# A fourth half of the semantic scores moved from TensorE to ScalarE and GpSimd, in a two-layer cross-attention kernel

## The chip, the cores and the metric

The kernel runs on one core of a Trainium2 chip. The metric is the device time of one execution in microseconds. Three executions of the kernel before took 814.81 to 814.98 us, median 814.97.

## The reference, cut to what matters

Two layers of cross-attention over 8 items of 256 queries with 160 channels (20 heads of 8) against 512 keys, 77 of text and 435 of image.

```python
scores = einsum('bhqd,bhkd->bhqk', q_h, ip_k_h) * scale          # image keys, each head
text_probs = softmax(einsum('bqc,bkc->bqk', q, k_text) * scale)   # first layer only
sem = einsum('bqc,bnc->bqn', text_probs @ text, ip) * scale
fused = scores + 0.5 * sem[:, None, :, :]        # the same sem for all 20 heads
ip_out = (softmax(fused) * spatial_mask) @ ip_v_h
out = (text_out + ip_out) @ Wout + bout + residual
```

So in the first layer, and only there, each head's scores get one and the same array of semantic scores added before the exponential. The second layer is plain.

## The kernel before, in words

The kernel first prepares all 8 items (keys, queries, values, semantic scores, to about 176 us of the trace). Then it runs 16 items, 8 of the first layer and 8 of the second, each as five groups (g0 to g4) of four heads. The order of every engine's instructions within a group is written out by hand as 16 steps: a table such as EXP_AT says at which step a piece of work stands in its engine's queue. The queues run side by side and wait for each other by semaphores.

A head's scores with keys as rows and queries as columns are 512 keys x 256 queries. A group's four heads make eight *halves* i = 0 to 7 (head i // 2, 256 of the keys each) of 128 x 512 elements. The path of one half:
- *scores i* on TensorE: `by_key`, line 728, two matmuls into one of two PSUM banks (bank i % 2). Before them TensorE waits, in `bank_read`, until half i - 2 has been read out of that bank.
- the semantic scores are added in one of three ways. Halves in ADDED (2, 6, 7): VectorE reads the bank and adds, into `probs` in SBUF (line 1102), *addition i*. Halves in POOLED: ScalarE copies the bank into `probs` (line 940, *copy i*) and GpSimd adds in place (line 530, *addition i*). The rest: TensorE adds them in the bank by two further passes with an identity matrix (line 733), since the array stands split into two parts.
- *exponential i* on ScalarE (line 933), from `probs` or straight from the bank, into `probs`.
- the product with the values, one group later, on TensorE (line 746, into `pv_bank`), copied by ScalarE (line 951), turned on TensorE (line 756), and divided on VectorE (lines 1083 and 1086, `weighed`).

In the layer's other strand, TensorE computes the same scores with queries as rows two groups ahead (`by_query`, line 699), VectorE takes their maxima (lines 1065 and 1073), GpSimd splits the maxima into three bf16 parts (lines 501 to 508), TensorE turns them (`turn_max`, line 769, step 6), ScalarE copies the turned rows (line 946), and a DMA puts them beside the queries for the next group's scores. By these rows the maxima are subtracted in the matmul itself.

The orders in a group of the first layer that matter here:
- TensorE: scores 0 at step 0, 1 at 2, 2 at 4, 3 at 6 with `turn_max`, 4 at 8, 5 at 10, 6 at 12, 7 at 14; products with the values at 5 and 11; the turn of the products at 15.
- ScalarE: copy i at step 2i, ahead of an exponential of the same step; exponentials by EXP_AT; the turned rows at 6, the copy of pv at 11.
- VectorE: additions 2, 6 and 7 at 4, 12 and 14, the maxima between them, at 15 the last maximum and `weighed`.
- GpSimd: at step 0 the join of the weighed values (lines 517 and 520, which waits for `weighed` of VectorE), the split of the maxima, addition 0, and the placing of values (lines 485 and 486); then the other additions, each at step 2i.

Some groups have extra work. In g1 the item before is projected out (TensorE at 9 and 15, ScalarE's two copies to oT, line 957, at 10). In g2 its result is turned and the next layer's queries are computed (TensorE 9 and 15, ScalarE 10 and 15). In g3 GpSimd splits these queries at step 0 behind the placing of the values (lines 576 and 579). In g4 it adds the bias at step 3 (line 570). The first item has none of these but the bias.

Of the kernel before, what the change touches and what calls it, by code (L numbers as in the profile page):

```python
# [39 lines left out]
FUSED = 4  # L40
HALVES = 2 * HG
ADDED = (2, 6, 7)
POOLED = (0, 3, 4)


STEPS = 2 * HALVES
# [3 lines left out]
PE_TURN_O, PE_TURN_VALUES, PE_Q1 = ((9, 9), (15, 12), 15)  # L50
PE_PV = ((5, 5, 11, 11), (2, 2, 10, 10))
PE_OUT = (15, 14)
EXP_AT = ((8, 2, 4, 12, 15, 10, 12, 14), (0, 2, 4, 6, 8, 10, 12, 14))
ACT_TAKE, ACT_COPY, ACT_HI = ((6, 6), (11, 10), 15)
DVE_WEIGH, DVE_FINISH, DVE_REST = ((15, 13), 1, 15)
DVE_MAX = ((2, 4, 7, 8, 9, 9, 14, 15), (3, 7, 10, 14))
# [22 lines left out]
def build(nc, x, xT, ctxT, mask, wk_text, wk_ip, wv_text, wv_ip, wq, wo, bo,  # L79
# [10 lines left out]
    with ExitStack() as ctx:  # L90
# [3 lines left out]
        def sem(name):  # L94
            return ctx.enter_context(nc.semaphore(name))
# [135 lines left out]
        s_added = Signal(sem("s_added"), len(ADDED) * NG)  # L231
        s_pooled = Signal(sem("s_pooled"), len(POOLED) * NG)
        s_copied = Signal(sem("s_copied"), len(POOLED) * NG)
        weighed_ready = Signal(sem("weighed_ready"), NG)
# [14 lines left out]
        pe_signals = [a_ready, m_turned, s_ready, pv_ready, values_ready, o_turned, y_turned, y_mm, q1_mm, products]  # L249
        act_signals = [*([s_copied] if POOLED else []), act_prep, m_row_out, probs_ready, pv_copied, oT_ready, yT_ready, q1_hi]  # L250
        dve_signals = [dve_prep, a_taken, s_added, inv_ready, weighed_ready, y_ready, q1_rest]
        pool_signals = [*([s_pooled] if POOLED else []), split_done, m_split, v_placed, joined, res_biased, q1_split]
        dma_signals = [*ctx_in, *x_in, *unit_stored, sem_q_stored, sem_k32_stored, sem_k_stored, *kq_in, m_row_in, sem_q_in, sem_k_in,
# [30 lines left out]
        def added(g, i, which=ADDED):  # L284

            return len(which) * g + sum(a <= i for a in which)

        def exps(layer, g, i):

            return HALVES * g + sum((EXP_AT[layer][k], k) <= (EXP_AT[layer][i], i) for k in range(HALVES))  # L290

# [174 lines left out]
        def _(pool):  # L466
# [56 lines left out]
            def add_semantic(n, g, i, slot):  # L523

                j, part = divmod(i, 2)
                if g == 0 and i == POOLED[0]:
                    pool.wait_ge(sem_k_in.sem, sem_k_in.at(n, 2))
                pool.wait_ge(s_copied.sem, s_copied.at(n, added(g, i, POOLED)))
                keys = slice(part * 512, (part + 1) * 512)
# [336 lines left out]
        def _(act):  # L866
# [52 lines left out]
            def exponentials(n, layer, g, i):  # L919
                j, part = divmod(i, 2)  # L920
                place = probs[:, (HG * g + j) % RING, part * 512:(part + 1) * 512]
                if layer == 0 and i in POOLED:
                    act.wait_ge(s_pooled.sem, s_pooled.at(n, added(g, i, POOLED)))
                    src = place
                elif layer == 0 and i in ADDED:
                    act.wait_ge(s_added.sem, s_added.at(n, added(g, i)))
                    src = place
                else:
                    act.wait_ge(s_ready.sem, s_ready.at(n, HALVES * g + i + 1))

                    act.wait_ge(pv_ready.sem, pv_ready.at(n, (HG * g + j - RING) // HG + 1))
                    src = by_key_bank[i % 2][:, :]
                act.activation(place, src, ACT.Exp, scale=SCALE).then_inc(probs_ready.sem, 1)  # L933
# [33 lines left out]
            def item(n, layer, slot):  # L967
                edge = isinstance(n, int)
                for g in range(NG):
                    for at in range(STEPS):  # L970
                        if layer == 0 and at % 2 == 0 and at // 2 in POOLED:
                            copy_scores(n, g, at // 2)
                        for i in range(HALVES):
                            if EXP_AT[layer][i] == at:
                                exponentials(n, layer, g, i)
# [238 lines left out]
```

## Time and profile before

| | |
|---|---|
| median of 3 | 814.97 us |
| profiled execution | 813.98 us, span 812.2 us |
| TensorE busy | 765.4 us (94%) |
| VectorE busy | 612.8 us (75%) |
| ScalarE busy | 534.8 us (66%) |
| GpSimd busy | 357.4 us (44%) |
| mean granted TensorE clock | 0.989 of full |

The first layer's items run from about 179 to 523 us. Busy time is the union of an engine's instructions; matmuls are pipelined and their ends are modelled, so TensorE's figure is not its peak. In a dense stream the duration of an instruction is longer than the distance to the next one's start, as they overlap; the prediction goes by the starts.

### The profile page before, as it was taken

The numbers are of one execution on the slowest core, as the hardware profiler recorded it, in microseconds if no ns is written. First come the engines' busy times: TensorE is split into PE (matmuls) and PEld (weight loads), VectorE is DVE, ScalarE is ACT, GpSimd is POOL, SyncE is SP. The second block draws the span as 40 slices with busy tenths as digits, with TensorE's granted clock in tenths as the row PEclk, the third lists the DMA queues.
The fourth block names the chain that finished last, engine by engine and source line by source line (L and its number), as shares of the span: only waits on it lengthen the run. The fifth ranks groups of instructions, "written<-read, shape, count | busy, mean of one in ns | idle before, by whom it ended". The sixth has DMA issues, their size and how long they took to land.

```text
span 812.2 us, 18625 instructions
## 1 busy us (share of the span) xinstructions
PE 765.4 (94%) x5872; PEld 418.0 (51%) x5872; DVE 612.8 (75%) x1569; ACT 534.8 (66%) x1139; POOL 357.4 (44%) x829
## 2 busy tenths in 40 slices
PE   5999999859999999999999999899999999999996
PEld 4667667514455455545454545454544545455453
DVE  5444454469989888989989898878788887878871
ACT  2444434318788788787877788767676677766764
POOL 1222222226676676776767675723233232322321
PEclk9999999969999999999999999999999999999999
DMA  8999999973243525344435341324232232332311
GB/s 233 345 316 308 307 297 334 320 255 105 78 129 93 153 67 163 86 124 122 112 107 143 102 123 53 102 74 127 68 93 77 69 91 71 91 90 75 90 30 29
DMA packets 94348, 114.80 MB, mean 141 GB/s; under 512 B 8349, under 2 KB 73885, under 8 KB 94237
## 3 DMA queue, kind: packets, MB, share of 16 engines
q1 hardware_dynamic: 94260, 113.72, 46.6%
q8 instruction: 44, 0.72, 0.4%
q14 instruction: 44, 0.35, 0.1%
HBM read 59.80 MB, written 49.96 MB: 135 GB/s over the span
## 4 chain that ended last, share of the span: by engine, by line
PE 44%; issue 24%; POOL 11%; DVE 9%; ACT 6%; SPq 3%; DMA 1%; POOLq 0%; DVEq 0%; ACTq 0%
PE pv_bank L746 15%; PE by_key L728 12%; PE by_query L699 8%; ACT probs L933 5%; DVE fused L1073 4%; POOL probs L474 3%; POOL probs L530 2%; PE by_key L733 2%; PE pv_bank L756 2%; SPq L343 1%; DVE mx L1065 1%; PE misc L792 1%; DVE probs L1102 1%; PE misc L783 1%; DVE weighed L1086 1%
## 5 line engine op out<-in xcount | busy, mean ns | idle before, releaser
L933 ACT ACTIVATE probs<-by_key 128x512 f32<-128x512 f32 x400 | 219.1, 588 | 57.9 <-PE by_key L728 49.0
L728 PE MATMUL by_key<-qs,ks 120*128 120x256 bf16 x1280 | 230.7, 276 | 16.4 <-DMA qs<-mrow 5.8
L699 PE MATMUL by_query<-ks,qs 96*128 96x512 bf16 x640 | 211.6, 386 | 7.6 <-DVE mx L1073 6.9
L933 ACT ACTIVATE probs<-probs 128x512 f32<-128x512 f32 x240 | 142.0, 623 | 53.4 <-DVE probs L1102 43.3
L728 PEld LDWEIGHTS by_key<-qs,ks 120*128 120x128 bf16 x1280 | 95.2, 98 | 153.8 <-issue 73.9
L746 PE MATMUL pv_bank<-probs,vtile 128*32 128x256 f32 x2560 | 171.1, 385 | 0.8 <-ACT probs L933 0.8
L1076 DVE TENSOR_REDUCE mx<-by_query 128x2 f32<-128x870 f32 x160 | 169.0, 1056 | 0.0
L517 POOL TENSOR_TENSOR weighed<-weighed,mask_sb 128x64 f32<-128x64 f32 x80 | 23.4, 292 | 246.1 <-DVE weighed L1086 246.1
L1065 DVE TENSOR_REDUCE mx<-by_query 128x2 f32<-128x154 f32 x320 | 100.7, 315 | 25.9 <-PE by_query L699 21.7
L746 PEld LDWEIGHTS pv_bank<-probs,vtile 128*32 128x32 f32 x2560 | 67.1, 109 | 85.9 <-issue 32.7
L1073 DVE CUSTOM_DVE_ANT_0 fused<-by_query,ctx_sb 128x435 bf16<-128x435 f32 x160 | 92.0, 605 | 0.0
L474 POOL TENSOR_TENSOR probs<-probs 128x512 bf16<-128x512 f32 x32 | 37.0, 1155 | 123.9 <-DVE probs L1029 123.9
L1073 DVE CUSTOM_DVE_ANT_0 fused<-by_query,sem_q 128x435 bf16<-128x435 f32 x144 | 82.8, 605 | 0.0
L699 PEld LDWEIGHTS by_query<-ks,qs 96*128 96x128 bf16 x640 | 60.1, 98 | 37.3 <-DVE mx L1073 16.6
L530 POOL TENSOR_TENSOR probs<-probs,sem_k 128x512 f32<-128x512 f32 x60 | 75.6, 1273 | 6.0 <-ACT probs L940 5.9
L530 POOL TENSOR_TENSOR probs<-probs,wv_sb 128x512 f32<-128x512 f32 x60 | 75.7, 1276 | 0.0
L940 ACT ACTIVATE probs<-by_key 128x512 f32<-128x512 f32 x120 | 69.5, 579 | 8.5 <-PE by_key L728 8.4
L1025 DVE TENSOR_TENSOR probs<-by_query,probs 128x512 f32<-128x512 f32 x32 | 22.1, 691 | 66.0 <-ACT probs L878 55.9
L951 ACT ACTIVATE sums<-pv_bank 128x256 f32<-128x256 f32 x80 | 30.7, 384 | 42.2 <-PE pv_bank L746 42.1
L733 PE MATMUL by_key<-sem_k,id_r 128*128 128x512 f32 x160 | 57.5, 440 | 0.0
L1102 DVE TENSOR_TENSOR probs<-by_key,wv_sb 128x512 f32<-128x512 f32 x60 | 39.5, 687 | 15.9 <-PE by_key L728 15.7
L1083 DVE RECIPROCAL inv<-pv_bank 128x16 f32<-128x16 f32 x80 | 20.4, 255 | 41.0 <-PE pv_bank L756 41.0
(117 smaller groups left out, 942.7 us busy)
## 6 DMA issues: line engine op xcount, KB each, us to landing
ks<-k_stack SPq DMA_DIRECT2D x80, 288.0 KB
k_stack<-probs SPq DMA_DIRECT2D x48, 384.0 KB, 4.7
qs<-q_stack SPq DMA_DIRECT2D x80, 144.0 KB
sem_k_dram<-probs SPq DMA_DIRECT2D x16, 512.0 KB, 4.6
sem_k<-sem_k_dram SPq DMA_DIRECT2D x12, 512.0 KB, 4.9
k_stack<-probs SPq DMA_DIRECT2D x48, 96.0 KB, 3.5
q_stack<-probs SPq DMA_DIRECT2D x24, 192.0 KB, 2.2
q_stack<-q_parts SPq DMA_DIRECT2D x24, 192.0 KB, 3.2
```

The lines of the kernel that those rows point to most:

```text
L474: pool.tensor_tensor(parts[u][:, 2, :], rest[u], parts[u][:, 1, :], ALU.subtract).then_inc(split_done.sem, 1)
L530: pool.tensor_tensor(probs[:, (HG * g + j) % RING, keys], probs[:, (HG * g + j) % RING, keys], sem_k32[slot][:, keys], ALU.add).then_inc(s ...
L699: mm = pe.matmul(by_query_bank[j % 2][:, t, :], qs[0:MROW, g, j, t * P:(t + 1) * P], ks[0:MROW, g, j, :], start=True, stop=True)
L728: mm = pe.matmul(o[:, c * S:(c + 1) * S], ks[0:KROWS, g, j, k * P:(k + 1) * P], qs[0:KROWS, g, j, :], start=(not here or c == 0), stop=not ...
L733: mm = pe.matmul(o[:, :], id_r[:, :], sem_k[slot][:, p, :], start=False, stop=(p == 1), skip_group_check=True)
L746: mm = pe.matmul(pv_bank[VW * j:VW * (j + 1), 0:S], vtile[:, g, c, j, :], probs[:, (HG * g + j) % RING, c * S:(c + 1) * S], start=(c == 0) ...
L933: act.activation(place, src, ACT.Exp, scale=SCALE).then_inc(probs_ready.sem, 1)
L940: act.activation(probs[:, (HG * g + j) % RING, part * 512:(part + 1) * 512], by_key_bank[i % 2][:, :], ACT.Copy).then_inc(s_copied.sem, 1)
L1065: dve.tensor_reduce(mx[:, g, :, 0, j], scores[:, :, 0:T], AX, ALU.max)
L1073: last = dve.tensor_tensor_reduce(discard[:, f0:f0 + L - T], scores[:, t, T:L], sem_q[slot][:, t, :], 1.0, -3.0e38, ALU.add, ALU.max, mx[: ...
L1076: last = dve.tensor_reduce(mx[:, g, :, 1, j], scores[:, :, T:L], AX, ALU.max)
L1102: dve.tensor_tensor(probs[:, (HG * g + j) % RING, keys], by_key_bank[i % 2][:, :], sem_k32[slot][:, keys], ALU.add).then_inc(s_added.sem, 1)
```

## The change

Half 1 joins the halves in POOLED: its scores are copied by ScalarE (at step 2, where its exponential stood), GpSimd adds the semantic scores in place, and the two passes of line 733 for it go; half 5 alone keeps them. EXP_AT moves the exponentials of the first layer: 0 from step 8 to 7, 1 from 2 to 9, 2 from 4 to 5, 6 from 12 to 13. The waits follow from the same tables: scores 3 wait for copy 1 in place of exponential 1, and exponential 1 for addition 1.

```diff
-POOLED = (0, 3, 4)
+POOLED = (0, 1, 3, 4)
...
-EXP_AT = ((8, 2, 4, 12, 15, 10, 12, 14), (0, 2, 4, 6, 8, 10, 12, 14))
+EXP_AT = ((7, 9, 5, 12, 15, 10, 13, 14), (0, 2, 4, 6, 8, 10, 12, 14))
```

So ScalarE's order in a group was: copy 0, exp 1, exp 2, copy 3, rows, copy 4, exp 0, exp 5, pv, exp 3, exp 6, exp 7, exp 4. It is now: copy 0, copy 1, exp 2, copy 3, rows, exp 0, copy 4, exp 1, exp 5, pv, exp 3, exp 6, exp 7, exp 4. GpSimd's was: join, split, addition 0, placing, [queries in g3], [bias in g4], addition 3, addition 4. It is now: join, split, addition 0, placing, [queries in g3], addition 1, [bias in g4], addition 3, addition 4.

## Rows read from the trace of the kernel before

**Rows 1.** The windows view, one item: busy us (and instructions) by engine, clock, DMA.

```profile
344.65:387.79 43.14, 41.26 (x348) 21.92 (x344) 38.71 (x128) 34.27 (x71) 29.93 (x60) 1.00 0.41 117
```

**Rows 2.** The waits of the same stretch: total us, times, longest us.

```profile
POOL weighed L517 <- DVE weighed L1086: 11.1, 5, 3.2
PEld misc L769 <- POOL mpart L508: 0.9, 3, 0.4
```

**Rows 3.** Timeline of GpSimd, its additions: start us, us, engine, line, operation, count.

```profile
344.65 1.27 POOL L530 TENSOR_TENSOR probs<-probs,wv_sb 128x512 f32<-128x512 f32 x1
...
353.03 1.27 POOL L530 TENSOR_TENSOR probs<-probs,sem_k 128x512 f32<-128x512 f32 x1
...
354.64 2.51 POOL L530 TENSOR_TENSOR probs<-probs,sem_k 128x512 f32<-128x512 f32 x2
...
361.09 1.27 POOL L530 TENSOR_TENSOR probs<-probs,sem_k 128x512 f32<-128x512 f32 x1
...
369.84 1.26 POOL L530 TENSOR_TENSOR probs<-probs,sem_k 128x512 f32<-128x512 f32 x1
...
378.88 1.27 POOL L530 TENSOR_TENSOR probs<-probs,sem_k 128x512 f32<-128x512 f32 x1
...
382.30 2.51 POOL L530 TENSOR_TENSOR probs<-probs,sem_k 128x512 f32<-128x512 f32 x2
...
387.79 1.27 POOL L530 TENSOR_TENSOR probs<-probs,sem_k 128x512 f32<-128x512 f32 x1
```

**Rows 4.** Timeline of TensorE's matmuls, g0 (scores 1 to 7) and a turn in g2.

```profile
349.48 0.38 PE L728 MATMUL by_key<-qs,ks 120*128 120x256 bf16 x2
...
350.17 0.89 PE L699 MATMUL by_query<-ks,qs 96*128 96x512 bf16 x2
351.14 0.39 PE L728 MATMUL by_key<-qs,ks 120*128 120x256 bf16 x2
...
352.69 0.39 PE L728 MATMUL by_key<-qs,ks 120*128 120x256 bf16 x2
353.12 0.28 PE L769 MATMUL misc<-id_b,mpart 128*128 128x128 bf16 x2
...
355.69 0.39 PE L728 MATMUL by_key<-qs,ks 120*128 120x256 bf16 x2
...
356.13 0.38 PE L728 MATMUL by_key<-qs,ks 120*128 120x256 bf16 x2
...
369.94 0.29 PE L769 MATMUL misc<-id_b,mpart 128*128 128x128 bf16 x2
```

**Rows 5.** Timeline of VectorE: additions 6 and 7, then `weighed`.

```profile
356.12 1.29 DVE L1102 TENSOR_TENSOR probs<-by_key,sem_k 128x512 f32<-128x512 f32 x2 [0.47 <-PE by_key L728]
...
358.97 0.29 DVE L1086 TENSOR_TENSOR weighed<-pv_bank,inv 128x128 f32<-128x128 f32 x1
```

**Rows 6.** Timeline of ScalarE in g0, g1 and g3.

```profile
350.51 0.57 ACT L940 ACTIVATE probs<-by_key 128x512 f32<-128x512 f32 x1
...
354.35 0.61 ACT L933 ACTIVATE probs<-probs 128x512 f32<-128x512 f32 x1
354.87 0.58 ACT L933 ACTIVATE probs<-by_key 128x512 f32<-128x512 f32 x1
...
363.96 0.62 ACT L957 ACTIVATE oT<-misc 128x256 f32<-128x256 f32 x2
364.49 0.38 ACT L951 ACTIVATE sums<-pv_bank 128x256 f32<-128x256 f32 x1
364.77 2.49 ACT L933 ACTIVATE probs<-probs 128x512 f32<-128x512 f32 x4
...
383.61 2.19 ACT L933 ACTIVATE probs<-probs 128x512 f32<-128x512 f32 x4 [0.71 <-POOL probs L530]
```

**Rows 7.** An early gap of TensorE (timeline), and the window behind it.

```profile
165.78 0.61 PE L699 MATMUL by_query<-ks,qs 96*128 96x512 bf16 x2 [2.58 <-DVE mx L1073]
...
166.00:170.00 4.00, 2.57 (x7) 0.38 (x6) 4.00 (x16) 0.00 (x0) 0.20 (x1) 0.67 1.00 305
```

## The prediction

> **What bounds the kernel now.** I read the windows view first, over one whole item of the first layer [rows 1]: in 43.14 us TensorE is busy for 41.26, VectorE for 38.71, ScalarE for 34.27, GpSimd for 29.93. That looks like a TensorE bound, and the change takes two passes from TensorE. But the ends of matmuls are modelled, so I read the waits next [rows 2]: TensorE's load for the turn of the maxima (line 769) waits for GpSimd's split in 3 of 5 groups, and GpSimd itself idles 11.1 us an item, always for VectorE's `weighed`. An engine that is late though it has spare time sits in a loop. The timelines of the four engines give the loop.
>
> Names: a group is one of the five steps g0 to g4 of an item. A is the start of GpSimd's addition for half 0, T the start of the maxima's turn on TensorE; the groups here have A = 344.65 (g4), 353.03 (g0), 361.09 (g1), 369.84 (g2), 378.88 (g3), 387.79 (g4 again) [rows 3], so the periods are 8.38, 8.06, 8.75, 9.04, 8.91, in sum 43.14. The g0 group, step by step:
> - A 353.03; T 353.12, held by the end of the split, .09 behind A [rows 3, 4].
> - TensorE then works through to scores 6 at 355.69, T + 2.57, and scores 7 at 356.13, T + 3.01 [rows 4].
> - VectorE adds half 6 at 356.12, .43 after scores 6 began; the two additions take 1.29, so that for half 7 (the last .69) starts at 356.72 [rows 5]. `weighed` starts at 358.97, 2.25 later, with no idle row between.
> - GpSimd's join and split, and the next A at 361.09, 2.12 after `weighed` [rows 3, 5].
> So the next A comes (addition 7) + 4.37, and the period is 3.69 + 4.37 = 8.06. The scores of half 1 and their two passes lie between the next scores 0 and the next turn, ahead of the turn's wait: they are not on this loop.
>
> **The change part by part.**
> *Two passes removed, 40 times.* Scores 1 start at 349.48 and the next matmul at 350.17 [rows 4]: .69 for what costs .22 without passes (scores 6 and one by-query matmul take 356.13 - 355.69 = .44 together). That is .47 a group, 18.8 in all. It falls in slack: the next scores 2 wait for copy 0, whose bank is released .63 after its start (350.51 to 351.14) [rows 4, 6], and then the turn waits for the split. In g0 the gain is 0; I take 0 in all groups, and .47 is the other end.
>
> *A copy where exponential 1 was.* Both are one slot on ScalarE at the same place (copy 1 directly behind copy 0). It needs no passes, so it can only be earlier, and bank 1 is released no later. Cost 0; cover: the idle time before exponential 2, which waits for VectorE.
>
> *One more addition on GpSimd, and exponential 1 behind it.* On GpSimd the order is: addition 0, placing the values, and (in g3) the two instructions that split the next layer's queries; only then the new addition 1. Additions follow each other in 1.25 and the next one starts at A + 1.61 (353.03 to 354.64) [rows 3]. ScalarE can exponentiate 1.31 after an addition started (382.30 to 383.61) [rows 3, 6]. So exponential 1, now at step 9, cannot start before A + 2.92. In g0 of before, exponential 0 starts at 354.35 (A + 1.32) and exponential 5 .52 later, at A + 1.84 [rows 6].
>
> What is queued behind the new wait: ScalarE holds exponential 5 (step 10) behind exponential 1. Exponential 5 is what frees PSUM bank 1 for scores 7. So exponential 5 is at A + 2.92 + .52 = A + 3.44, scores 7 at + .63 = A + 4.07 (before A + 3.10), addition 7 at + .43 = A + 4.50 (before A + 3.69), and the next A at + 4.37 = **A + 8.87**. Every link is an order on one queue or a wait of the program, so 8.87 is a floor for every group, and the two-pass saving is nowhere in it. Exponential 0 now stands ahead of copy 4: copy 4 at A + 1.83, bank 0 free at A + 2.46, and scores 6 want it at T + 2.57 = A + 2.66. That is hidden with .20 to spare.
>
> Group by group:
> - g0: 8.87 - 8.06 = .81.
> - g1: 8.87 - 8.75 = .12 (it was TensorE's own extra work that made it long; this hides the rest).
> - g2: paced by TensorE from T, so it shifts with T. In g1 ScalarE now runs: exponential 5 at A + 3.44, + .52, the two copies of oT .53 (363.96 to 364.49), the copy of pv .28 (to 364.77), four exponentials 2.19 [rows 6], copy 0 at A + 6.96, scores 2 at A + 7.59. From scores 2 to the turn TensorE needs 352.69 + .22 - 351.14 = 1.77 [rows 4], so T of g2 is A + 9.36, .49 behind g2's own A where it was .10 behind (369.94 against 369.84) [rows 3, 4]: + .39.
> - g3: from A to the second addition 3.42 (378.88 to 382.30) and not 1.61 [rows 3], the 1.81 being the query split that the new addition stands behind: the floor is 8.87 + 1.81 = 10.68, against 8.91: + 1.77.
> - g4: 8.87 - 8.38 = .49. Its bias addition stands behind the new addition and delays only additions 3 and 4.
> In sum .81 + .12 + .39 + 1.77 + .49 = 3.58 an item. Seven items have all extras: 25.1. The first has no extras: its first two groups fill the pipeline (0), three cost .81: 2.4. Together 27.5.
>
> The profiled execution took 813.98 (span 812.2 and 1.8 around it), .99 under the median 814.97. 813.98 + 27.5 = 841.5, and on the scale of the medians **842.5**.
>
> Unseen before is only how the new additions and exponentials fit between the others. Low end: g2 nothing, first item nothing: 3.19 x 7 = 22.3, 837.3; and .1 less in each of 35 groups, should a slot be shorter: 834. High end: ScalarE's chain (exponential 5, then .52 + .28 + 2.19 to copy 0, .63 + 1.77 to the turn) gives T = A + 8.83 in a plain group, .13 from the loop's 8.96. If it is the later one by .4 in each of 35 groups, 14 more: 856. I take the loop, since its links are measured in steady groups.
>
> One rule of the Trainium skill has another price for the added instruction: "GPSIMD Engine Reference", section 3.1, gives about 2.6 cycles an element at 1.2 GHz for an operation of two inputs and calls the engine the wrong one for plain elementwise work. By it, 512 elements would take an estimated 1.11 us, where the trace has 1.27; the loop would be .16 shorter in 38 groups, and the time 836.5.
>
> **The rivals.**
> *TensorE is the bound* (faster). For it: 41.26 of 43.14 busy. Then each group gives back the .47: 814.97 - 18.8 = 796. Against: the loop of 8.06 explains g0 to .01 without the passes, and exponential 5 stands behind exponential 1 in any case. It would need exponential 1 never to be waited for.
> *Hidden* (no change). GpSimd has 11.1 us idle an item and the new additions take 5 x 1.25 = 6.3; ScalarE has 8.9 idle. If exponential 5 found scores 7 late anyway, the time stays at 815. Against: bank 1 is wanted at A + 3.1 in g0.
> *The clock falls* (slower than forecast). In g3 scores 7 now start at A + 1.61 + 1.81 + 1.31 + .52 + .63 = A + 5.88, while TensorE is through with scores 6 at about A + 3.5: a gap of 2.4. Early in this trace a gap of 2.58, with short ones behind it, is followed by a stretch at a mean granted clock of .67, on its way from 2.4 to 1.2 GHz [rows 7]. If that happens once in each of 7 items, TensorE's part from scores 2 to the turn (1.77) doubles and so does a third of the 2.57 from there to scores 6: 2.6 an item, 18 in all, 861. Against: the stretches around that early gap were thin too, here they are dense. The Trainium skill's page "TensorE: Matmul & The Clock Gate", section "Why this matters for your kernels", warns of idle gaps between bursts of matmuls for this reason.
> The range ends below this one.
>
> **How the numbers follow.** The forecast has .82; the clock .07; TensorE as the bound .05; hidden .03; slower by less than the range's low end .03. The range 833 to 857 takes in both ends above and leaves the others out. What can be told from no change is about 0.2%, 1.6 us. Faster .05, same .03, slower .92.
>
> **What would show it.** In the changed kernel's trace: periods between additions 0 of 8.9 in g0, g1 and g4, near 9.4 in g2, near 10.7 in g3; ScalarE idle before exponential 1, released by GpSimd's addition, about .5 and more in each group; TensorE waiting for ScalarE's exponential ahead of scores 7, some .6 in plain groups and 2 in g3; VectorE's idle time between additions 6 and 7, which stood back to back. The forecast is wrong if additions 6 and 7 stay back to back, if scores 7 don't wait, or if the period of g3 stays near 9.

## The result

The changed kernel takes 846.95 us (median of 4 runs, 843.52 to 849.54) against 814.98 before (4 runs): a ratio of 1.0385, 95% interval [1.0368, 1.0402]. It is slower by 32 us. The profiled execution took 848.34, 34.4 more than that of before (813.98). The four executions of the changed kernel rank by their mean granted clock, from 843.52 at .987 to 849.54 at .974; the profiled one has .978.

The page of the changed kernel, busy time by engine and the granted clock in 40 slices:

```profile
PE 763.4 (90%) x5792; PEld 408.2 (48%) x5792; DVE 614.6 (73%) x1569; ACT 552.0 (65%) x1179; POOL 407.6 (48%) x869
...
PEclk9999999879999999999999999999999999999999
```

The windows view of its second item (columns as in [rows 1]):

```profile
225.46:272.12 46.66, 39.98 (x340) 20.04 (x334) 38.98 (x128) 36.28 (x76) 36.19 (x65) 1.00 0.37 109
```

That item's waits (engine and what it waited with, what released it: idle us, times, the longest):

```profile
POOL weighed L517 <- DVE weighed L1086: 8.4, 5, 1.9
DVE probs L1102 <- PE by_key L728: 6.2, 8, 1.5
...
ACT probs L933 <- POOL probs L530: 5.0, 8, 1.7
...
PE by_key L728 <- ACT probs L933: 2.9, 4, 1.6
```

And one line of the waits view of the kernel before, for the stretch of [rows 2]:

```profile
ACT probs L933 <- POOL probs L530: 1.0, 2, 0.7
```

The item is 46.66 long where it was 43.14 [rows 1], though TensorE is busy 1.3 us less in it. GpSimd still idles 8.4 us for VectorE, where it idled 11.1 [rows 2]. ScalarE's wait for GpSimd's additions has grown from 1.0 to 5.0, and TensorE's wait for ScalarE's exponential is new.

The steps of the new loop, in g0 of that item (timelines of GpSimd, TensorE, ScalarE and VectorE; columns as in [rows 3]):

```profile
225.46 1.28 POOL L530 TENSOR_TENSOR probs<-probs,wv_sb 128x512 f32<-128x512 f32 x1
227.08 3.77 POOL L530 TENSOR_TENSOR probs<-probs,wv_sb 128x512 f32<-128x512 f32 x3
234.40 1.27 POOL L530 TENSOR_TENSOR probs<-probs,wv_sb 128x512 f32<-128x512 f32 x1
...
226.02 0.28 PE L769 MATMUL misc<-id_b,mpart 128*128 128x128 bf16 x2
...
229.59 0.39 PE L728 MATMUL by_key<-qs,ks 120*128 120x256 bf16 x2 [0.23 <-ACT probs L933]
...
228.41 0.63 ACT L933 ACTIVATE probs<-probs 128x512 f32<-128x512 f32 x1 [0.34 <-POOL probs L530]
228.95 0.58 ACT L933 ACTIVATE probs<-by_key 128x512 f32<-128x512 f32 x1
...
229.18 1.53 DVE L1102 TENSOR_TENSOR probs<-by_key,wv_sb 128x512 f32<-128x512 f32 x2 [0.65 <-PE by_key L728]
232.26 0.29 DVE L1086 TENSOR_TENSOR weighed<-pv_bank,inv 128x128 f32<-128x128 f32 x1
```

A = 225.46. Addition 1 starts at A + 1.62, exponential 1 at A + 2.95, exponential 5 at A + 3.49, scores 7 at A + 4.13, `weighed` at A + 6.80, the next A at + 8.94. VectorE's two additions took 1.29 back to back [rows 5]; the pair now takes 1.53, as the second, waiting for scores 7, starts .24 later.

In g3, where the query split stands ahead of addition 1, the same links are longer:

```profile
252.48 1.28 POOL L530 TENSOR_TENSOR probs<-probs,wv_sb 128x512 f32<-128x512 f32 x1
...
255.92 3.73 POOL L530 TENSOR_TENSOR probs<-probs,wv_sb 128x512 f32<-128x512 f32 x3
263.19 1.27 POOL L530 TENSOR_TENSOR probs<-probs,wv_sb 128x512 f32<-128x512 f32 x1
...
257.21 0.63 ACT L933 ACTIVATE probs<-probs 128x512 f32<-128x512 f32 x1 [1.65 <-POOL probs L530]
...
258.38 0.39 PE L728 MATMUL by_key<-qs,ks 120*128 120x256 bf16 x2 [1.62 <-ACT probs L933]
```

And what was not in the forecast: from the fourth item on, each g0 is 9.95 to 10.15 long and not 8.94. These are the additions 0 that bound such a g0 (the fifth item's), and TensorE's product with the values at its head, 1.76 for 1.07 (timeline):

```profile
366.62 1.27 POOL L530 TENSOR_TENSOR probs<-probs,sem_k 128x512 f32<-128x512 f32 x1
...
376.77 1.27 POOL L530 TENSOR_TENSOR probs<-probs,sem_k 128x512 f32<-128x512 f32 x1
...
365.95 1.76 PE L746 MATMUL pv_bank<-probs,vtile 128*32 128x256 f32 x16
```

The windows view at that place; the value behind the five engines' pairs, .55 and .60, is the mean granted clock, as a share of full speed, so most of this stretch ran at 1.2 GHz:

```profile
366.00:368.00 2.00, 2.00 (x19) 0.82 (x19) 2.00 (x7) 0.63 (x1) 1.75 (x6) 0.55 0.01 2
368.00:370.00 2.00, 2.00 (x11) 1.25 (x9) 0.63 (x3) 1.71 (x4) 2.00 (x4) 0.60 0.00 0
```

The clock falls a sixth time where the second layer begins. The first two joins behind the last A of the first layer (timeline of GpSimd) and the windows view between them:

```profile
556.10 0.29 POOL L517 TENSOR_TENSOR weighed<-weighed,mask_sb 128x64 f32<-128x64 f32 x1 [0.88 <-DVE weighed L1086]
...
564.39 0.29 POOL L517 TENSOR_TENSOR weighed<-weighed,mask_sb 128x64 f32<-128x64 f32 x1 [6.09 <-DVE weighed L1086]
...
557.00:561.00 4.00, 4.00 (x29) 2.00 (x29) 1.74 (x4) 1.65 (x4) 1.04 (x5) 0.57 0.03 8
```

### The profile page after: what moved, and what is told of

Same layout as the page of the kernel before. It is cut to its first block, busy times and chain, and to the rows that moved or that the text cites. A ratio compares the mean times of both kernels' runs of the same rounds, so it can differ in the third digit from the quotient of the medians.

```text
span 846.6 us, 18545 instructions
## 1 busy us (share of the span) xinstructions
PE 763.4 (90%) x5792; PEld 408.2 (48%) x5792; DVE 614.6 (73%) x1569; ACT 552.0 (65%) x1179; POOL 407.6 (48%) x869
## 4 chain that ended last, share of the span: by engine, by line
PE 38%; issue 23%; POOL 19%; ACT 7%; DVE 7%; SPq 3%; DMA 1%; POOLq 0%; DVEq 0%; ACTq 0%
PE pv_bank L746 13%; PE by_key L728 12%; POOL probs L530 8%; PE by_query L699 7%; ACT probs L933 6%; DVE fused L1073 3%; POOL probs L474 3%; PE pv_bank L756 2%; PE misc L792 2%; DMA qs<-mrow 1%; DVE weighed L1086 1%; DVE mx L1065 1%; POOL q_parts L579 1%; POOL o_sb L520 1%; POOL weighed L517 1%
## 5 line engine op out<-in xcount | busy, mean ns | idle before, releaser
L728 PE MATMUL by_key<-qs,ks 120*128 120x256 bf16 x1280 | 233.3, 279 | 37.7 <-ACT probs L933 23.9
L699 PE MATMUL by_query<-ks,qs 96*128 96x512 bf16 x640 | 213.9, 390 | 20.6 <-DVE mx L1073 19.9
L933 ACT ACTIVATE probs<-by_key 128x512 f32<-128x512 f32 x360 | 195.4, 588 | 50.2 <-PE by_key L728 50.2
L933 ACT ACTIVATE probs<-probs 128x512 f32<-128x512 f32 x280 | 163.8, 623 | 78.9 <-DVE probs L1102 42.5
L746 PE MATMUL pv_bank<-probs,vtile 128*32 128x256 f32 x2560 | 175.5, 393 | 0.8 <-ACT probs L933 0.8
L530 POOL TENSOR_TENSOR probs<-probs,sem_k 128x512 f32<-128x512 f32 x80 | 100.5, 1275 | 2.2 <-ACT probs L940 2.2
L530 POOL TENSOR_TENSOR probs<-probs,wv_sb 128x512 f32<-128x512 f32 x80 | 100.6, 1278 | 0.1
L940 ACT ACTIVATE probs<-by_key 128x512 f32<-128x512 f32 x160 | 89.2, 582 | 11.5 <-PE by_key L728 11.1
L699 PEld LDWEIGHTS by_query<-ks,qs 96*128 96x128 bf16 x640 | 62.5, 99 | 42.9 <-DVE mx L1073 32.0
L1102 DVE TENSOR_TENSOR probs<-by_key,sem_k 128x512 f32<-128x512 f32 x60 | 40.8, 689 | 24.5 <-PE by_key L728 22.9
```

Of the source, the lines that this page charges most:

```text
L530: pool.tensor_tensor(probs[:, (HG * g + j) % RING, keys], probs[:, (HG * g + j) % RING, keys], sem_k32[slot][:, keys], ALU.add).then_inc(s ...
L699: mm = pe.matmul(by_query_bank[j % 2][:, t, :], qs[0:MROW, g, j, t * P:(t + 1) * P], ks[0:MROW, g, j, :], start=True, stop=True)
L728: mm = pe.matmul(o[:, c * S:(c + 1) * S], ks[0:KROWS, g, j, k * P:(k + 1) * P], qs[0:KROWS, g, j, :], start=(not here or c == 0), stop=not ...
L746: mm = pe.matmul(pv_bank[VW * j:VW * (j + 1), 0:S], vtile[:, g, c, j, :], probs[:, (HG * g + j) % RING, c * S:(c + 1) * S], start=(c == 0) ...
L940: act.activation(probs[:, (HG * g + j) % RING, part * 512:(part + 1) * 512], by_key_bank[i % 2][:, :], ACT.Copy).then_inc(s_copied.sem, 1)
L1102: dve.tensor_tensor(probs[:, (HG * g + j) % RING, keys], by_key_bank[i % 2][:, :], sem_k32[slot][:, keys], ALU.add).then_inc(s_added.sem, 1)
```

## The experiments

The theory: one loop through the four engines sets each group's period, and the change lengthens it through the order of ScalarE's queue (exponential 5 behind exponential 1). Rivals: the mere amount of work on GpSimd and ScalarE; TensorE as the bound; the clock.

This table stands for all runs. Periods are the distances between GpSimd's additions 0 in one item without a fall of the clock, each from the timeline of that run's profile. "Falls" is the number of first-layer groups that are 1.0 to 1.8 longer than their like in other items of the same run, the granted clock being at 1.2 GHz in part of them.

| kernel | g0 | g1 | g2 | g3 | g4 | item | falls | median us | ratio to before, 95% |
|---|---|---|---|---|---|---|---|---|---|
| before | 8.06 | 8.75 | 9.04 | 8.91 | 8.37 | 43.13 | 0 | 814.98 | 1 |
| changed | 8.94 | 8.99 | 9.09 | 10.71 | 8.93 | 46.66 | 5 | 846.95 | 1.0385 [1.0368, 1.0402] |
| x1 no passes | 8.07 | 8.75 | 9.05 | 8.71 | 8.57 | 43.15 | 2 | 818.47 | 1.0048 [1.0025, 1.0071] |
| x2 exp 5 first | 8.06 | 9.46 | 9.05 | 8.93 | 9.58 | 45.08 | 3 | 836.63 | 1.0273 [1.0250, 1.0296] |
| x3 query split late | 8.92 | 8.99 | 9.08 | 9.06 | 8.93 | 44.98 | 2 | 833.97 | 1.0238 [1.0221, 1.0255] |
| x4 both | 9.53 | 8.74 | 9.06 | 8.93 | 8.06 | 44.32 | 2 | 828.25 | 1.0177 [1.0155, 1.0200] |
| x7 and bias late | 8.74 | 8.82 | 9.05 | 8.94 | 8.07 | 43.62 | 0 | 819.52 | 1.0065 [1.0038, 1.0093] |
| x8 order alone | 8.07 | 8.74 | 9.05 | 8.90 | 8.37 | 43.13 | 0 | 816.10 | 1.0007 [0.9998, 1.0016] |
| x5 filled gaps | 8.93 | 9.00 | 9.07 | 10.72 | 8.92 | 46.64 | 0 | 843.76 | 1.0382 [1.0343, 1.0420] |
| x6 swap 3 and 5 | 7.89 | 8.69 | 8.92 | 8.79 | 8.48 | 42.77 | 0 | 811.82 | 0.9957 [0.9941, 0.9972] |
| x9 swap, step 9 | 8.39 | 8.69 | 8.92 | 8.83 | 9.32 | 44.15 | 1 | 824.47 | 1.0102 [1.0083, 1.0122] |
| x10 swap, no passes | 7.86 | 8.71 | 8.59 | 8.58 | 8.71 | 42.45 | 4 | 817.37 | 1.0022 [1.0013, 1.0032] |
| x11 swap, bias last | 7.89 | 8.70 | 8.91 | 8.83 | 8.45 | 42.78 | 0 | 812.66 | 0.9974 [0.9965, 0.9984] |
| x12 swap, both last | 7.88 | 8.74 | 8.91 | 8.85 | 7.85 | 42.23 | 0 | 806.17 | 0.9894 [0.9879, 0.9909] |

**x1: the passes taken away and nothing added.** This kernel leaves the semantic scores out of half 1.

```diff
# the kernel before
-                if here:
+                if here and i != 1:      # half 1: the matmuls close the bank themselves
                     for p in range(2):
                         mm = pe.matmul(o[:, :], id_r[:, :], sem_k[slot][:, p, :], ...
```

> The kernel before, in which the semantic scores are left out of half 1 of the first layer: its two TensorE passes are gone and nothing takes their place. Loop theory: in groups g0 and g4 the loop through VectorE and GpSimd (8.06) has no pass on it, so nothing is gained there; only the three groups that TensorE paces before (g1, g2, g3) can give back up to .47 each: at most 3 x .47 x 8 = 11 us, so 803 to 814. TensorE-bound theory: .47 in all 40 groups, 796.

Nothing is gained over an item: g3 gives .20 and g4 takes it back. What the change removes from TensorE was worth 0 here. The time, 818.47, even lies above the expected 803 to 814, since TensorE now idles in front of its waits and the clock falls in two groups. At one of them TensorE waited twice and then ran the next product at half speed (timeline of TensorE):

```profile
298.42 0.39 PE L699 MATMUL by_query<-ks,qs 96*128 96x512 bf16 x1 [0.67 <-DVE mx L1073]
299.51 0.52 PE L728 MATMUL by_key<-qs,ks 120*128 120x256 bf16 x2 [0.70 <-ACT probs L940]
...
300.39 1.94 PE L746 MATMUL pv_bank<-probs,vtile 128*32 128x256 f32 x16
```

The windows view around them, with the granted clock at .58:

```profile
299.00:303.00 4.00, 3.49 (x24) 1.46 (x25) 3.19 (x11) 1.67 (x4) 3.58 (x10) 0.58 0.04 11
```

**x8: the new order of exponentials 0, 2 and 6 without the moved half.**

```diff
# the kernel before
-EXP_AT = ((8, 2, 4, 12, 15, 10, 12, 14), ...
+EXP_AT = ((7, 2, 5, 12, 15, 10, 13, 14), ...
```

> The kernel before with only the new order of exponentials 0, 2 and 6 (steps 7, 5, 13), half 1 still on TensorE with its exponential at step 2. Loop theory: copy 4 stands behind exponential 0 with .2 to spare, nothing else waits: 815 to 816. Rival, that the new order and not the moved half costs the time: well above 820.

No difference in any group. The cost lies with half 1.

**x2: exponential 5 ahead of exponential 1.**

```diff
# the changed kernel
-EXP_AT = ((7, 9, 5, 12, 15, 10, 13, 14), ...
+EXP_AT = ((7, 10, 5, 12, 15, 9, 13, 14), ...
```

> The changed kernel with exponential 5 put ahead of exponential 1 on ScalarE (steps 9 and 10 exchanged), all work unchanged. Loop theory: scores 7 no longer wait for addition 1, additions 6 and 7 stand back to back again, and what is left is ScalarE's later copy 0 (about A + 6.3 and not A + 5.4): periods near 8.3 in plain groups, g3 near 9.2; 822 to 832. Rival, that GpSimd's and ScalarE's extra work as such is what costs: no difference, 843 to 850.

With every engine's work the same, 10 of the 32 us are back: g0 is at 8.06 again and g3 at 8.93, and VectorE's two additions are back to back (its timeline, g0 of the third item):

```profile
273.67 1.29 DVE L1102 TENSOR_TENSOR probs<-by_key,sem_k 128x512 f32<-128x512 f32 x2 [0.47 <-PE by_key L728]
```

So it was the order, not the amount, that made these two long. The kernel as a whole misses the range by 5 us: g1 (9.46) and g4 (9.58) are longer than forecast, and the clock falls in three of the g4. In both the turn comes late, .59 behind A in that item's g1 and 1.53 behind it in g4, for .10 and .30 in the kernel before: copy 0, which starts the way to the turn, is held up in the group ahead, g0 and g3. The copies to oT are not the reason for g1, as x4 has them at the same place and g1 at 8.74. For g3 the reason is the query split in front of its additions, as x4 shows: with the split moved and the bias left where it was, g4 is at 8.06.

**x3: the query split of g3 behind addition 4. x4: both edits.**

```diff
# the changed kernel
-POOL_JOIN, POOL_SPLIT, POOL_PLACE, POOL_Q1 = ((0, 0), (0, 0), (0, 3), (0, 0))
+POOL_JOIN, POOL_SPLIT, POOL_PLACE, POOL_Q1 = ((0, 0), (0, 0), (0, 3), (9, 9))
```

> The changed kernel with the query split of g3 on GpSimd moved from step 0 (ahead of addition 1) to step 9 (behind addition 4). Loop theory: the 1.8 of g3 goes, its period falls from 10.7 to about 8.9 to 9.1, 12 us in 7 items; the gap of 2 us ahead of scores 7 in g3 goes with it, and if that gap is what brings the clock down in g0 of five items, another 5 to 6: about 829. Rival, that the clock falls for another reason: 835 and a mean clock as low as in the changed kernel. Rival, that the split's place doesn't matter: 847.

> Both of the last two edits together in the changed kernel. Loop theory: plain groups near 8.3, g3 near 8.6 to 9.0: 815 to 823, still not under the kernel before, as ScalarE's copy 0 stands later by one slot. Rival, that the exponential's place and the split's place each hide the other's gain: as the better of the two alone, 826 to 829.

In x3 g3 goes from 10.71 to 9.06, 1.65 of the split's 1.8, and all others stay on the loop of 8.9 to 9.1; the time is 5 us above the 829 expected. The long gap ahead of scores 7 in g3 is gone too, but two of the five falls of the clock are left, both in a g0. One is in the third item (timeline of GpSimd, windows view):

```profile
269.64 1.27 POOL L530 TENSOR_TENSOR probs<-probs,sem_k 128x512 f32<-128x512 f32 x1
...
279.77 1.27 POOL L530 TENSOR_TENSOR probs<-probs,sem_k 128x512 f32<-128x512 f32 x1
...
269.00:273.00 4.00, 4.00 (x28) 2.12 (x28) 2.79 (x10) 2.49 (x6) 3.75 (x8) 0.57 0.02 4
```

What is left ahead of it are waits of .67, .85, .67 and .75 in g3 and g4. So g3's long gap is not needed for a fall; with it there were five, without it two, in one profile each.

x4 has g1 to g4 within .02 of the kernel before or under it and one long group, g0 at 9.53 behind g4's bias. It misses its range by 5 us, for that group and for two falls of the clock, both in a g0.

**x7: also the bias of g4 at step 9.**

```diff
# x4
-PE_YT, ACT_YT, POOL_BIAS, ACT_OT = (9, 10, 3, 10)
+PE_YT, ACT_YT, POOL_BIAS, ACT_OT = (9, 10, 9, 10)
```

> The changed kernel with exponential 5 ahead of exponential 1, the query split at step 9 and also the bias addition of g4 at step 9. Before this edit the one long group left is g0 (9.56 for 8.07), behind the bias. Loop theory: the bias no longer delays additions 3 and 4, ScalarE's copy 0 comes .8 earlier, g0 returns to 8.1 to 8.5: 7 to 11 us less, 817 to 821. Rival, that g0 is long for the clock alone: 825.

g0 falls by .79, about the bias's own .86, to 8.74 and not to the 8.1 to 8.5 expected. With three orders put right, 27 of the 32 us are back, and the fourth half on GpSimd still costs .6%. The turn in g0 is now .59 behind A, where it was .10: ScalarE's copy 0 comes one slot later.

**x5: the clock.** TensorE's idle time ahead of scores 7 is filled with matmuls whose results nobody reads.

```diff
# the changed kernel, TensorE's queue at step 13
+    if layer == 0 and g >= 3 and at == 13:
+        pe.wait_ge(m_row_out.sem, m_row_out.at(n, g + 2))
+        for _ in range(8 if g == 3 else 4):
+            pe.matmul(misc[:, :], id_b[:, :], ks[:, g, 0, :], start=True, stop=True)
```

> The changed kernel with idle time of TensorE ahead of scores 7 filled: eight bf16 matmuls of 512 columns into the unused bank in g3 and four in g4 of the first layer, whose results nobody reads. They add 12 x .21 = 2.6 us of TensorE work an item and nothing to the loop. Clock theory: the extra 1.2 in g0 of five items is the clock at 1.2 GHz after the gaps; with them filled it stays at 2.4 GHz, all g0 periods are 8.9, and the time is 5 to 6 us less: about 841. Rival, that the late g0 has another cause and TensorE's work is the matter: no difference or slower, 847 to 850.

The granted clock at the place shown above is 1.00, and all g0 are at 8.91 to 8.93 (windows view of x5):

```profile
366.00:368.00 2.00, 1.99 (x26) 0.96 (x19) 2.00 (x7) 1.49 (x4) 1.92 (x6) 1.00 0.00 0
368.00:370.00 2.00, 2.00 (x23) 0.92 (x21) 1.45 (x7) 1.68 (x4) 2.00 (x3) 1.00 0.14 31
```

Work was added to TensorE and the profiled execution is 6.3 us shorter (842.09), although g3 of the first item, which has no query split and so no gap of that size to fill, is .7 longer. The sixth fall is gone as well; the first two joins behind the last A of the first layer (timeline of GpSimd) and the windows view between them:

```profile
551.59 0.29 POOL L517 TENSOR_TENSOR weighed<-weighed,mask_sb 128x64 f32<-128x64 f32 x1 [1.04 <-DVE weighed L1090]
...
558.46 0.29 POOL L517 TENSOR_TENSOR weighed<-weighed,mask_sb 128x64 f32<-128x64 f32 x1 [4.69 <-DVE weighed L1090]
...
552.00:556.00 4.00, 3.90 (x40) 1.78 (x42) 2.80 (x5) 2.88 (x7) 1.45 (x7) 1.00 0.11 30
```

On the medians, 843.76 against 846.95, the intervals of the two ratios overlap. Three of the four executions took 842.09 to 844.34 at mean granted clocks of .990 to .985; the fourth, without a profile, took 851.85 at .974, so in that one the filling did not hold the clock. The traces show the effect and the medians alone would not. The edit fills gaps in g3 and in g4 and does not tell them apart.

**x6: the passes of another half.** If half 1's passes are in slack, half 5's are not: they stand between the turn and scores 6, on the loop. Half 3's would stand ahead of the turn.

```diff
# the kernel before
-POOLED = (0, 3, 4)
+POOLED = (0, 4, 5)
...
-EXP_AT = ((8, 2, 4, 12, 15, 10, 12, 14), ...
+EXP_AT = ((8, 2, 4, 6, 12, 15, 12, 14), ...
```

> The kernel before with halves 3 and 5 exchanged: half 5 goes the way over ScalarE and GpSimd (POOLED 0, 4, 5), half 3 gets the two passes on TensorE, exponential 3 at step 6 and exponentials 4 and 5 at 12 and 15. The amount of work on every engine is that of the kernel before. Loop theory: the passes of half 5 stand between the turn and scores 6 and so on the loop; half 3's stand ahead of the turn, in its slack. The loop falls from 8.06 by up to .47; with ScalarE's chain (copy 0 at about A + 5.0, scores 2 at 5.6, the turn at 7.85) about 7.7: .3 to .4 in 40 groups, 12 to 16 us, 799 to 803. Rival, that it is the amount of work on each engine that sets the time: 815.

Faster by .4% with the same work on every engine, but about a quarter of the 12 to 16 us expected: .17 in g0, .05 to .13 in g1 to g3, and g4 longer by .1. The loop's .47 is gone, and another chain stands just behind, ScalarE's: copy 0, then scores 2 .64 later, then the turn 2.24 later, the passes of half 3 being in that stretch. Scores 0 also wait for the DMA of the turned rows, which is 4.05 behind the turn at 351.72, but the period doesn't hang on it: in the item before, where that wait is .32, g0 is as long, 7.88. From x6's timelines of ScalarE and TensorE:

```profile
355.77 0.39 PE L728 MATMUL by_key<-qs,ks 120*128 120x256 bf16 x2 [0.61 <-DMA qs<-mrow]
...
356.72 0.57 ACT L940 ACTIVATE probs<-by_key 128x512 f32<-128x512 f32 x1
...
357.36 0.39 PE L728 MATMUL by_key<-qs,ks 120*128 120x256 bf16 x2
...
359.60 0.28 PE L769 MATMUL misc<-id_b,mpart 128*128 128x128 bf16 x2
```

**x10: x6 and no passes in half 1.** The edit of x1 on x6; like x1 it leaves the semantic scores out of half 1.

> The kernel with halves 3 and 5 exchanged, and the semantic scores left out of half 1, whose two TensorE passes are gone: the same edit that gained nothing on the kernel before. If after the exchange TensorE's own sum holds g0 to g3 (7.88, 8.69, 8.92, 8.83), the .47 is now worth its price there, down to VectorE's floor of 7.6 in g0: .3 in g0 and .4 in the three others, 1.5 an item, 12 us: about 800. Rival, that the passes of half 1 lie in slack still: 812.

Neither expectation holds. The passes are worth .33 in g2, so there they were no longer in slack; g3's .21 is taken back by g4 (8.71 for 8.48), as in x1, and g0 and g1 give nothing. In g0 it is ScalarE's chain again (timelines of ScalarE and TensorE in x10): copy 0, then scores 2 .63 later, then the turn 2.25 later.

```profile
356.17 0.57 ACT L940 ACTIVATE probs<-by_key 128x512 f32<-128x512 f32 x1
...
356.80 0.39 PE L728 MATMUL by_key<-qs,ks 120*128 120x256 bf16 x2
...
359.05 0.28 PE L769 MATMUL misc<-id_b,mpart 128*128 128x128 bf16 x2
```

The fall of the clock takes more than the passes give: four of the g4 are about 10.2 for 8.7, and the time is 5.6 us above x6's.

**x9, x11, x12: GpSimd's extra work behind its additions, on x6.** x9 has query split and bias at step 9, x11 the bias at 11, x12 both at 11.

```diff
# x6, for x12
-POOL_JOIN, POOL_SPLIT, POOL_PLACE, POOL_Q1 = ((0, 0), (0, 0), (0, 3), (0, 0))
-PE_YT, ACT_YT, POOL_BIAS, ACT_OT = (9, 10, 3, 10)
+POOL_JOIN, POOL_SPLIT, POOL_PLACE, POOL_Q1 = ((0, 0), (0, 0), (0, 3), (11, 11))
+PE_YT, ACT_YT, POOL_BIAS, ACT_OT = (9, 10, 11, 10)
```

> The kernel with halves 3 and 5 exchanged, and GpSimd's query split (g3) and bias addition (g4) at step 9, behind the three additions. Loop theory: in g3 and g4 the exponentials of halves 4 and 5 no longer wait 1.8 and .8 for GpSimd's extra work, so that ScalarE's next copy 0 and the turn behind it come earlier; g4 could fall from 8.46 to about 8.0, g3 by .1 to .3: 3 to 5 us less than the exchange alone, 807 to 809. Rival, that TensorE's own sum holds g3 and g4 already: 812.

> The kernel with halves 3 and 5 exchanged and only the bias addition of g4 moved, to step 11, which is behind addition 5 (at step 9 it stood ahead of it). Loop theory: in g4 additions 4 and 5 come .84 earlier, so exponential 5 and copy 0 do, and the turn of the next g0 no longer lags: g4 8.46 to about 8.1; 2 to 3 us less than the exchange alone: 808 to 810. Rival, that GpSimd's place of the bias doesn't matter in g4: 812.

> As the last, with the query split of g3 at step 11 too, behind addition 5. Loop theory: exponentials 4 and 5 of g3 come 1.8 earlier, but the join of the next group then waits for GpSimd, .3 to .7 late; g4 and g0 decide: 806 to 811. Rival, that the late join costs more than the exponentials give: above 812.

x9 was placed wrongly: in x6 the additions stand at steps 0, 8 and 10, so step 9 is between additions 4 and 5, not behind all three. At step 0 the split runs in part while GpSimd would wait for copy 4; at step 9 it runs behind addition 4, and in g3 addition 5 starts 5.87 behind A for 4.67 in x6. So exponential 5 comes later and g4 is at 9.32: some 12 us more than x6, the same fault as the change's. x11 changes nothing: g4 stays at 8.45, and the time, 812.66, is the rival's 812 and not 808 to 810. x12 takes g4 to 7.85, and the kernel to 806.17, in its range of 806 to 811 and 1.1% under the kernel before: g4 was held by the lateness it had from g3's exponentials, behind the query split, not by the bias. The turn in g4 is .27 behind A for .86 in x6. Its GpSimd, g3 to the next g0:

```profile
374.63 1.28 POOL L530 TENSOR_TENSOR probs<-probs,sem_k 128x512 f32<-128x512 f32 x1
377.48 2.50 POOL L530 TENSOR_TENSOR probs<-probs,sem_k 128x512 f32<-128x512 f32 x2 [1.17 <-ACT probs L940]
380.62 1.15 POOL L579 TENSOR_TENSOR q_parts<-q_rest,q_parts 128x512 bf16<-128x512 f32 x1
383.48 1.27 POOL L530 TENSOR_TENSOR probs<-probs,sem_k 128x512 f32<-128x512 f32 x1
...
391.33 1.27 POOL L530 TENSOR_TENSOR probs<-probs,wv_sb 128x512 f32<-128x512 f32 x1
```

## Why the prediction was right, and where it was off

The direction, the mechanism and the range (833 to 857) held. By its steps:

- *The passes are in slack, 0 and not 18.8.* Right, and shown by x1 on the kernel before. It is no property of the passes: with halves 3 and 5 exchanged, the same two were worth .33 in g2 (x10).
- *Addition 1 behind placing, exponential 5 behind exponential 1, scores 7 behind exponential 5, additions 6 and 7 apart.* Right link by link: A + 1.62, 2.95, 3.49, 4.13 for 1.61, 2.92, 3.44, 4.07. x2 shows that the order is the cause in g0 and g3. The period is 8.94 for 8.87, the .07 lying in links that are each .01 or .02 longer. Two signs came out smaller than foretold: in g0 ScalarE idles .34 before exponential 1 (forecast .5 and more) and TensorE .23 ahead of scores 7 (forecast some .6).
- *g0, g1, g4 at 8.87, g3 at 10.68.* Measured 8.94, 8.99, 8.93, 10.71. x3 shows the query split's part in g3, 1.65 of its 1.8.
- *g2 at 9.43.* Wrong by .34: 9.09. The step that failed is the turn .49 behind A at the end of g1. The sum let copy 0 start when the four exponentials ended, 2.19 behind their start; it starts 2.07 behind it. And g1 itself came out .12 longer than its floor. So the turn is only .23 behind A (243.39); from the turn to scores 7 TensorE took 3.89 for 3.99. In g2, then, TensorE gets to scores 7 without a wait, and additions 6 and 7 stand back to back. The timelines of ScalarE and TensorE around that turn:

```profile
239.15 2.17 ACT L933 ACTIVATE probs<-probs 128x512 f32<-128x512 f32 x4
241.22 1.05 ACT L940 ACTIVATE probs<-by_key 128x512 f32<-128x512 f32 x2
...
243.62 0.28 PE L769 MATMUL misc<-id_b,mpart 128*128 128x128 bf16 x2
...
247.51 0.38 PE L728 MATMUL by_key<-qs,ks 120*128 120x256 bf16 x2
```

- *The clock.* Given .07 as a rival, with a price of 2.6 in 7 items, and left out of the sum. It was the term most undersized: in the profile the clock fell in five g0, for 1.0 to 1.2 each by their periods, 5.9 together, and once more where the layers meet, 1.4. That TensorE's gaps bring it about is shown by x5. The rival named the one behind g3's scores 6 alone (1.99 between their by-query matmul and scores 7, forecast 2.4), and that was too narrow, as two falls are left in x3, where this gap is gone. It was treated as all or nothing beside the sum, when 7.3 of its 18 came. The Trainium skill's page "TensorE: Matmul & The Clock Gate", section "Why this matters for your kernels", names idle gaps between bursts of matmuls as the risk; here the traces agree that idle time was the cause, with no single gap above 2.0 in the first layer's items.
- *The crossing into the second layer* was in no term. The first two joins behind the last A of the first layer were 6.35 apart (524.00 to 530.35) and are 8.29 apart (556.10 to 564.39): 1.9 us, once. In x5, where the clock doesn't fall there, they are 6.87 apart (551.59 to 558.46). So some 1.4 of it is the clock again, and .5 is left, whose cause stays open.

Against the 27.5 forecast, the profile has 34.4: 7.3 more for the clock, .5 for the rest of the crossing, 2.5 less in g2 of seven items. The remainder of 1.6 is a difference and not measured by itself: groups .03 to .12 longer than forecast in seven items give some 1.9, and smaller terms of both signs stand at the start, in the first two items and at the end.

That the median fell 4.5 from the forecast and well inside the range is in part luck: the clock's 7.3, which the sum had at nothing, is partly offset by g2, and the range had room for it only because its high end allowed 14 us for ScalarE's chain, which did not come.

The price of the addition by the Trainium skill's page "GPSIMD Engine Reference", section 3.1 (an estimated 1.11 us), is not what the trace shows: additions follow each other in 1.25 here too (3.77 for three), and 836.5 would have been too low. The Trainium skill's advice on that page against GpSimd for plain elementwise work pointed the right way, but the size of the loss came from elsewhere: in x7 the same additions cost .6% with less urgent work behind them, in the changed kernel 3.8%.

## What to carry to other kernels

When engines feed each other in fixed queues, look for the loop first and price an edit by which of its links lie on it: two equal pieces of work on the same engine were worth 0 (half 1's passes, x1) and up to .17 a group (half 5's, exchanged for half 3's in x6). Ask of a new wait what stands behind it in the same queue and who needs that; here one exponential that nobody was waiting for held back one that freed a bank. Put work with a late deadline behind work with an early one: with all work kept, the exchange of halves 3 and 5 made the kernel .4% faster than before (x6), and GpSimd's extra work behind its additions made that 1.1% (x12), where the change had made it 3.8% slower. And where a step moves the next group's start, look at that group too: in x2 and x4 a group that got its time back handed the lateness on (x2: g3 at 8.93 and g4 at 9.58).

## What the hardware showed that was not expected

Taking work from TensorE can lower its clock though it stays busy most of the time. In x1 the waits at the fall were .67 and .70 us, in a stretch where the engine was otherwise at work; the stretch behind ran at a mean granted clock of .58 and its group was 1.5 us longer. All ten executions of x1 have a mean granted clock of .974 to .985, the thirteen of the kernel before beside them .985 to .992. In the profile of the changed kernel the fall came in the last five items and not in the first three, though ahead of the third item's g0 TensorE had the same waits as ahead of the fourth's (1.62, .84, .67 and .75 against 1.63, .84, .67 and .75), and the kernel's four runs spread over 6 us (843.52 to 849.54) where those of before spread over 2. What decides in which items it falls was not found. A kernel like this one has a price for idle time on TensorE that no sum over its loop shows.
